# The second LSTM layer follows 19 steps behind the first in place of 18

### What is the reference?

```python
def lstm(x, h0, Wx, Wh, b):                       # both layers
    preact = xw_t + prev_h @ Wh                   # xw = x @ Wx + b, 4 gates of 128
    next_c = sigmoid(f) * prev_c + sigmoid(i) * tanh(g)
    next_h = sigmoid(o) * tanh(next_c)            # 128 steps, one after the other

# first feed-forward: routing to 1 of 64 tiles, spline of 16, layer norm
cluster = argmax(calibrate(h @ cluster_sigs.T)); tile = argmax within it
comp = tanh(gelu(h @ w1 + b1) @ w2 + b2)
y = h + spline(comp, tile) * directions[tile] * scale
x1 = x + layernorm(y) * gamma + beta

# second feed-forward, on the hidden states h of the second LSTM over x1
s = h @ Win + bin
g = sum_j relu(s * W1[:, j] + b1[:, j]) * W2[:, j] + b2    # 16 knots
out = x1 + g @ Wout + bout
```

### What was edited?

LAG1 goes from 2 to 3, and the places move with it: the four groups of the second layer's input product from halves 14, 17, 18, 20 to 16, 18, 20, 22, the turning of x1 from half 13 to 15, the two groups of the first layer from 6, 12 to 12, 14, the scores from half 0 to 1, and the routing, inner sums, relus and the output add to other slots.

```diff
-LAG1 = 2
+LAG1 = 3
-EARLY_AT = [(0, s) for s in (0, 1, 2, 3, 6, 7)] + [(1, s) for s in (1, 2, 3, 5, 6, 7)] + [(2, 0), (2, 1)]
+EARLY_AT = [(0, s) for s in (0, 1, 2, 3, 6, 7)] + [(1, s) for s in range(1, STEPS)] + [(2, 0)]
...
-ROUTE_AT = [(0, 1), (0, 2), (1, 0), (1, 1), (2, 0), (2, 1), (2, 2), (3, 0), (3, 1), (4, 0), (4, 1), (4, 2), (5, 0), (6, 0),
+ROUTE_AT = [(1, 1), (2, 0), (2, 1), (2, 1), (2, 2), (3, 0), (3, 1), (4, 0), (4, 1), (4, 2), (5, 0), (5, 1), (5, 1), (6, 0),
             (6, 1), (7, 0), (7, 0)]
-SPLINE_AT = [(8, 1), (8, 2), (9, 0), (9, 1), (10, 0), (11, 1), (12, 1)]
+SPLINE_AT = [(8, 1), (8, 2), (9, 0), (9, 1), (10, 0), (11, 1), (13, 1)]
-INNER_AT = [(10, 1), (12, 2), (13, 1), (14, 2), (15, 1), (21, 1), (22, 2), (23, 1)]
+INNER_AT = [(10, 1), (12, 2), (14, 1), (14, 2), (15, 1), (16, 1), (22, 2), (23, 1)]
-OUT_AT, OUT_END_AT = (11, 0), [(6, 2), (4, 1)]
-
-FIRST_X_AT, L0_X_AT = [8, 9, 10, 11], [6, 12]
-L1_X_AT = [14, 17, 18, 20]
+OUT_AT, OUT_END_AT = (12, 1), [(6, 2), (4, 1)]
+
+FIRST_X_AT, L0_X_AT = [8, 9, 10, 11], [12, 14]
+L1_X_AT = [16, 18, 20, 22]
-TURN_TILE_AT, GATHER_AT, TURN_X1_AT, OUT_BIAS_AT, SCORE_BIAS_AT = 7, 8, 13, 3, 15
-
-FIRST_TANHS_AT, TANHS_AT, GELU_AT, S1_AT, S1_END_AT = (1, 0), (0, 0), (2, 1), (9, 0), (7, 1)
-H_TOK_AT, TILE_T_AT, SPLINE_ROW_AT, X1_T_AT = (6, 1), (7, 0), (8, 0), (13, 0)
+TURN_TILE_AT, GATHER_AT, TURN_X1_AT, OUT_BIAS_AT, SCORE_AT, SCORE_BIAS_AT = 7, 8, 15, 3, 1, 15
+
+TANHS_AT, GELU_AT, S1_AT, S1_END_AT = (1, 0), (2, 1), (9, 0), (7, 1)
+H_TOK_AT, TILE_T_AT, SPLINE_ROW_AT, X1_T_AT = (6, 1), (7, 0), (8, 0), (15, 0)
-RELU_AT = [(10, 0), (11, 0), (12, 0), (14, 0), (15, 0), (17, 0), (18, 0), (19, 0)]
+RELU_AT = [(10, 0), (11, 0), (12, 0), (13, 0), (14, 0), (16, 0), (18, 0), (19, 0)]
...
-                if (r.n, half) == (2, 4):
+                if (r.n, half) == (2, 2):
...
-                if half == 0 and c0.real:
+                if half == SCORE_AT and c0.real:
...
-                if here == (FIRST_TANHS_AT if r.n <= 2 else TANHS_AT) and c0.real:
+                if here == TANHS_AT and c0.real:
```

### Where does the old version spend its time?

How to read it: one execution, slowest core, us unless ns; L and a number is a source line. 1 busy time by engine, 2 the same in 40 slices (tenths; PEclk the granted TensorE clock), 3 DMA queues, 4 the chain that set the end, 5 groups by cost and what they waited for, 6 DMA issues and landing times.

```text
span 316.6 us, 14769 instructions
## 1 busy us (share of the span) xinstructions
PE 286.6 (91%) x5730; PEld 252.3 (80%) x5730; DVE 260.4 (82%) x1681; ACT 208.7 (66%) x857; POOL 92.9 (29%) x374
## 2 busy tenths in 40 slices
PE   5998898999999999999999999999999999866644
PEld 5566677889898998989999999999999998755533
DVE  3677688788989898998989898989898989875575
ACT  4545455577777777777777777777777776655551
POOL 3323344232322223232323232323232322212242
PEclk9999995555555555555555555555555555555555
DMA  4550000000000000000000000000000000000000
GB/s 137 151 162 15 2 2 3 2 4 3 3 13 2 11 4 11 4 12 3 11 4 11 2 11 5 11 2 12 4 3 14 2 11 4 11 1 10 10 2 18
DMA packets 7841, 5.62 MB, mean 18 GB/s; under 512 B 3416, under 2 KB 6747, under 8 KB 7771
## 3 DMA queue, kind: packets, MB, share of 16 engines
q1 hardware_dynamic: 7451, 4.40, 5.1%
q10 hardware_dynamic: 320, 0.27, 0.3%
HBM read 3.62 MB, written 1.05 MB: 15 GB/s over the span
## 4 chain that ended last, share of the span: by engine, by line
PE 57%; DVE 30%; ACT 7%; issue 4%; DMA 1%; POOL 0%; DVEq 0%; ACTq 0%
PE pre L560 34%; PE pre L537 14%; DVE h_high L1072 5%; DVE mixed L1059 5%; DVE gates L1066 4%; DVE inner L1163 3%; ACT gates L824 3%; ACT cell_tanh L828 3%; DVE h_now L1077 2%; PE ps_b L704 2%; PE pre L612 2%; PE ps_a L581 2%; DVE one_hot L1148 1%; DVE inner L1160 1%; DVE y L1184 1%
## 5 line engine op out<-in xcount | busy, mean ns | idle before, releaser
L560 PEld LDWEIGHTS pre<-h_high,whb 128*128 128x128 bf16 x3048 | 112.9, 107 | 48.3 <-DVE h_high L1072 37.7
L560 PE MATMUL pre<-h_high,whb 128*128 128x16 f16 x3048 | 127.0, 177 | 21.1 <-DVE h_high L1072 20.1
L444 POOL TENSOR_TENSOR h_low<-h_now,h_high 128x16 f16<-128x16 f32 x256 | 58.4, 228 | 212.2 <-DVE h_now L1077 210.7
L560 PE MATMUL pre<-h_low,whb 128*128 128x16 f16 x2032 | 95.2, 176 | 0.1
L828 ACT ACTIVATE cell_tanh<-gates 128x16 f32<-128x16 f32 x256 | 55.4, 216 | 50.5 <-DVE gates L1066 40.4
L824 ACT ACTIVATE gates<-pre 128x64 f32<-128x64 f32 x256 | 56.7, 221 | 38.6 <-PE pre L560 35.1
L560 PEld LDWEIGHTS pre<-h_low,whb 128*128 128x128 bf16 x2032 | 73.9, 105 | 1.1 <-POOL h_low L444 0.2
L537 PE MATMUL pre<-x_t,wx 128*128 128x128 f32 x192 | 71.9, 482 | 0.4 <-ACT x_t L876 0.4
L1059 DVE SCALAR_TENSOR_TENSOR mixed<-gates 128x48 f32<-128x48 f32 x256 | 53.7, 210 | 20.8 <-ACT gates L824 18.6
L1072 DVE TENSOR_TENSOR h_high<-mixed,cell_tanh 128x16 f16<-128x16 f32 x256 | 45.3, 177 | 21.7 <-ACT cell_tanh L828 14.3
L836 ACT ACTIVATE relus<-s,kb,kw 128x128 f32<-128x128 f32 x120 | 57.6, 483 | 0.0
(11 more groups left out here) (182 smaller groups left out, 311.1 us busy)
## 6 DMA issues: line engine op xcount, KB each, us to landing
x_beta<-in_x_tokens SPq DMA_DIRECT2D x4, 256.0 KB, 4.1
x_t<-in_x_turned SPq DMA_DIRECT2D x5, 192.0 KB, 3.6
out_x<-o_tok SPq DMA_DIRECT2D x15, 64.0 KB
wh<-in_L_cond_Wh SPq DMA_DIRECT2D x2, 256.0 KB, 3.1
wx<-in_L_cond_Wx ACTq DMA_DIRECT2D x1, 256.0 KB, 3.3
wx<-in_L_cond_Wx SPq DMA_DIRECT2D x1, 256.0 KB, 3.5
x_t<-in_x_turned SPq DMA_DIRECT2D x1, 64.0 KB, 3.1
beta<-in_L_ffn_norm_beta SPq DMA_DIRECT2D x1, 64.0 KB, 3.2
```

The costliest lines, as they stand in the source:

```text
L444: nc.gpsimd.tensor_tensor(h_low[l][p][:, now], h_now[l][:, :], h_high[l][p][:, now], ALU.subtract).then_inc(part_ready[l][1], 1)
L560: mm = pe.matmul(pre[l][p][:, q, s], whb[l][:, wp, g * D:(g + 1) * D], h_part_of(l, was, part, before), start=False, stop=True, skip_group ...
```

### What were the times without the change?

| | before |
|---|---|
| median of 3 runs | 318.37 us (318.31 to 318.74) |
| profiled execution, its own time | 318.42 us |
| its span in the trace | 316.6 us |
| TensorE busy, and its weight loads | 286.6 us (91%), 252.3 us (80%) |
| VectorE, ScalarE, GpSimd busy | 260.4, 208.7, 92.9 us |
| granted TensorE clock from the second eighth on | 0.5 |
| chain that ended last | TensorE 57%, VectorE 30%, ScalarE 7% |
| one inner sum on VectorE | 347 ns |

### What happened to the run time?

Change in run time: -0.6%.

The changed kernel takes 316.61 us (median of 6 runs, 315.78 to 316.69) beside 318.34 us for the kernel before (6 runs, 317.96 to 318.74). The ratio is 0.994, with a 95% interval of 0.9927 to 0.9953: 1.7 us faster.

What follows compares the result with a forecast made beforehand. The prediction took the number of steps from first to last to decide, a pair costing little more than a single step. It summed 318.37 + 1.96 (lag) - 0.7 (VectorE) = 319.6 us, range 317.4 to 321.0 us.

Steps and rivals of the forecast that it cites:

- The cost of the lag: Whole kernel: lag 19 makes two more steps with one layer alone and one pair fewer, 1.96 us more.
- the start stays otherwise as it was: Start of the kernel: apart from the lag's lone steps, its time was to stay unchanged, as was the final tail's.
- The sum stays: Halves 11 to 5 on TensorE: extra work is only permuted, five groups before and five after, so nothing is saved.
- an unbroken run of TensorE in the chain of waits: Halves 11 to 5, from 152.31 to 162.66: TensorE was read as holding the chain without a break.
- 0 to 0.05 us of idle gained in half 13: Half 13 is emptied and half 15 filled: 0 to 0.05 us of idle gained, nothing saved.
- At most 0.1 us a round on VectorE: Halves 5 to 11: an inner sum and the output add leave; at most 0.1 us a round, 0.7 us likeliest overall.
- The strongest way to the other side: Halves 0 to 3 run smoothly by alternation: 0.25 us a round, 3.4 us in all, 316.9 us; chance of faster 0.26.
- The chance for any faster outcome: Whole kernel: faster 0.26, beside 0.12 for within 0.2% and 0.62 for slower.

### Why was the prediction wrong?

The prediction was 319.6 us, slower, with a range of 317.4 to 321.0 us. The kernel took 316.61 us, 1.7 us faster than before.

**The main cause.** A half is one layer's step with the extra work laid behind it, and a group is one gate's part of an input product. The change puts TensorE's extra work between the steps so that long and short pieces alternate, and it clears ScalarE's and VectorE's slots for that. The round of eight step pairs falls from 16.66 to 16.37 us, 0.29 us, and some 13.5 rounds bring 3.97 us. The two ends of the kernel give back 2.33 us of it, of which the longer lag is 1.8 to 1.9 us; the rest is in the first layer's last lone steps, and its cause is open. With the scores and one group of the input product alone put back into their old halves, the changed kernel took 318.18 us, about as long as the kernel before (318.24 us), and the round 16.53 us: 0.16 of the 0.29 us are shown to hang on these two places. With the order, one relu and one inner sum changed and the lag left at 18, it took 315.36 us, with a round of 16.41 us.

**The cost of the lag: right.** Two steps more with one layer alone and one pair fewer were to cost 1.96 us. The lag alone, all places as before, cost 1.87 us (320.11 less 318.24 us). With the new order it cost 1.76 us (317.12 less 315.36 us). That the start stays otherwise as it was did not hold in full, by about 0.5 us.

**"The sum stays": the step that failed.** The prediction read an unbroken run of TensorE in the chain of waits, from half 11 to half 5, as an engine filled with work, and concluded that the same work in another order saves nothing. The run was unbroken, but not filled. The twenty matmuls of a step hold the chain for 0.52 us when their state is ready and 0.73 to 0.77 us when TensorE waits for it, and before the change it waited around half 0: halves 15 and 0 had only a bias (0.10 us) and the scores (0.39 us), and halves 1 and 2 had a group of 0.63 us each. The chain of waits of the kernel before, half 15 to half 3 (start us, us, what):

```profile
156.35 0.10 PE ps_a L713
156.46 0.77 PE pre L560 x20
157.23 0.39 PE ps_a L581 x5
157.61 0.73 PE pre L560 x20
158.34 0.63 PE pre L537 x2
158.97 0.52 PE pre L560 x20
159.49 0.63 PE pre L537 x2
160.11 0.52 PE pre L560 x20
```

That the long step holds a wait is seen in the timeline of the same kernel, where TensorE's weight loads stood idle for 0.19 us, until the new state was there for the step at 157.61:

```profile
157.57 0.40 PEld L560 LDWEIGHTS pre<-h_high,whb 128*128 128x128 bf16 x12 [0.19 <-DVE h_high L1072]
```

In these traces a layer's step follows its last one in no less than about 2.0 us (2.02 us with that layer alone). So idle time in light halves is lost, and dense halves add in full.

This can be put as a rule fitted after the fact to this kernel's numbers: the distance to the next half's gates is the larger of extra work + 0.52 us, and 2.0 us less the distance before it. For halves 12 to 4 it gives

- before: 1.15, 0.93, 1.15, 0.85, 1.15, 1.15, 1.15, 0.85, 1.15 = 9.53 us (measured 9.56)
- after: 1.15, 0.85, 1.15, 0.92, 1.15, 0.91, 1.15, 0.85, 1.15 = 9.28 us (measured 9.33)

It also fits a kernel that it was not made from. In the changed kernel with scores and one group put back, half 15 takes 0.92 us, so the rule gives half 0 the larger of 0.91 and 2.0 - 0.92 = 1.08 us; measured 1.08 us.

In half 0, before, the floor sets 1.15 us though the scores would need 0.39 + 0.52 = 0.91 us. After, a group stands there and needs those 1.15 us, and the scores take half 1, which falls from 1.15 to 0.91 us. The prediction counted 0 to 0.05 us of idle gained in half 13 and nothing saved in this stretch, halves 12 to 4; it gave 0.23 us a round.

**At most 0.1 us a round on VectorE: the size was right, the role was not.** The prediction gave at most 0.1 us a round to one inner sum and the output add leaving halves 5 to 11. There the round fell from 7.10 to 7.04 us, most of it in half 11 (0.95 to 0.91 us), which the output add left. But the slots of ScalarE and VectorE were not a side item. With the order alone changed, the scores' tanh and a relu met ahead of the cell's tanh in half 1, and an inner sum met two more routing operations in half 5: the kernel, with the lag as before, took 321.43 us, a loss of 3.2 us. With one relu and one inner sum moved, 315.36 us. With the changed kernel's relus, inner sums, output add and one spline step put back to their old slots, it took 326.43 us. The new slots with the scores and one group back in their old halves took 318.18 us, so they do not bring the net gain without the alternation; without them the gain becomes a loss.

**The strongest way to the other side** was stated in the prediction: halves 0 to 3 run smoothly once heavy and light ones alternate, 0.25 us a round, 316.9 us. That is what happened, at 0.29 us a round, 0.21 us of it in these halves (4.27 to 4.06 us). The chance for any faster outcome had been put at about one in four. The trace of the kernel before could have raised it: the two kinds of step in its chain, 0.52 and 0.77 us, were there to be read.

### What carries over to other kernels?

Where the chain of waits stays on one engine, compare the durations of like pieces in it before calling the engine full: a piece that is sometimes longer may hold a wait, and work moved to stand there may cost nothing. Here two interleaved recurrences, each with a floor for its step, had the shortest round in an order in which no two neighbouring halves were both heavy. The longer lag was not worth its two lone steps, since that order could be had without it: lag 18 with it took 315.36 us, less than the changed kernel's 316.61 us. Move the work of every engine together: here a place on one engine was good only together with the places on the others that its results met.

### What did the runs show that was not expected?

A few small operations in other slots can take back far more than the whole change brings, where their queue is shared with the chain. Putting back three relus, two inner sums, one spline step and one add changed no amount of work, and took 9.8 us (316.61 to 326.43 us), 0.73 us in each round (16.37 to 17.10 us). One way it does so is indirect: an inner sum on VectorE, itself off the chain, stood 0.32 us waiting for a late relu and held the new state behind it.
